# Attention items: a third score bank, one shared bank for the first key tile, and the values' results copied by ScalarE

### What is the reference?

```python
# x: (2, 4096, 2048); HQ, HKV, HD, WIN = 16, 4, 128, 512
scores = einsum('bhnqd,bhnkd->bhnqk', qb, kb) / hd
band = (ki >= qi + 1) & (ki <= qi + W)          # each query sees the last 512 keys
scores = where(valid, scores, neg)
probs = softmax(scores, axis=-1)
out = einsum('bhnqk,bhnkd->bhnqd', probs, vb)
...
x = layernorm(x + attn(x) @ Wo)
x = layernorm(x + ffn(x))       # silu(x @ Wg.T) * (x @ Wu.T) @ Wd.T, weights dequantized
```

### What was edited?

The scores of an item now lie in one of three banks, by n % 3, with the four later key tiles as one matmul of 512 columns; the first key tile goes to a fourth bank, which all items share. So item n waits for the exponential of item n-3, and its first key tile for the fold of item n-1. The order of the key tiles in the transposed probabilities moves by one block, and with it which of the two multiplies comes first. The reciprocal of an item is taken two items later, not one. The copy of the values' results to `attn` goes from VectorE to ScalarE, ahead of the exponential of the same step.

```diff
@@ -158,7 +158,7 @@
         st_y = sem("st_y")
         pe_p, pe_sc, pe_pv, pe_q = sem("pe_p"), sem("pe_sc"), sem("pe_pv"), sem("pe_q")
         pe_wo, pe_m, pe_wd, pe_dt, pe_f = (sem("pe_wo"), sem("pe_m"), sem("pe_wd"), sem("pe_dt"), sem("pe_f"))
-        ve_p, ve_min, ve_rec, ve_pv = sem("ve_p"), sem("ve_min"), sem("ve_rec"), sem("ve_pv")
+        ve_p, ve_min, ve_rec, ac_pv = sem("ve_p"), sem("ve_min"), sem("ve_rec"), sem("ac_pv")
         ve_fold, ve_part = sem("ve_fold"), sem("ve_part")
         po_nm = sem("po_nm")
         ld_pt = [sem(f"ld_pt{i}") for i in range(8)]
@@ -289,7 +289,7 @@
                 g, qt = m // 8, m % 8
                 t.wait_ge(ve_part, 2 * m + 2)
                 if m >= 2:
-                    t.wait_ge(ve_pv, m - 1)
+                    t.wait_ge(ac_pv, m - 1)
                 for b in range(5):
                     vo = 512 * (qt + b) + 128 * g
                     mm = t.matmul(bank(6 + m % 2), vT[:, vo:vo + 128],
@@ -307,7 +307,7 @@
                 elif j < 6:
                     t.wait_ge(ve_wo, wpos(0, j + 2) + 1)
                 else:
-                    t.wait_ge(ve_pv, 25 + j)
+                    t.wait_ge(ac_pv, 25 + j)
                 for h in range(HQ):
                     mm = t.matmul(bank(j), attn[:, T * h + 128 * j:T * h + 128 * j + 128],
                                   wo[b % 2][:, 512 * h:512 * h + 512], start=(h == 0), stop=(h == HQ - 1))
@@ -318,28 +318,28 @@
             for n in range(NIT + 16):
                 if n < NIT:
                     g, qt, hh = n // 32, (n // 4) % 8, n % 4
-                    if n < 2:
-                        t.wait_ge(ve_p, 29 + n)
-                        t.wait_ge(ac_p, 13 + n)
+                    if n == 0:
+                        t.wait_ge(ve_p, 29)
+                        t.wait_ge(ac_p, 14)
+                    if n == 2:
+                        t.wait_ge(ve_p, 30)
                     if n >= 16 and qt % 4 == 0:
 
                         t.wait_ge(ac_q, 4 * (n // 16 - 1) + hh + 1)
-                    if n >= 2:
-                        t.wait_ge(ac_exp, n - 1)
+                    if n >= 3:
+                        t.wait_ge(ac_exp, n - 2)
                     ql = qT[g % 2][:, T * hh + 128 * qt:T * hh + 128 * qt + 128]
                     kb = TK * g + 128 * qt
-                    sc = ps[n % 2]
-
-                    kl = kT[:, kb:kb + 640].rearrange("p (b q) -> p b q", b=5)
-                    t.matmul(sc[:, 256:512].rearrange("p (b q) -> p b q", b=2), ql, kl[:, 0:5:4, :],
-                             start=True, stop=(qt >= 4))
-                    if qt < 4:
-                        t.matmul(sc[:, 256:384], idn[:, :], msk[:, 0:128], start=False, stop=True)
-                    mm = t.matmul(sc[:, 512:896], ql, kT[:, kb + 128:kb + 512], start=True, stop=(qt >= 3))
+                    sc, far = bank(n % 3), bank(3)[:, 0:128]
+                    t.matmul(sc, ql, kT[:, kb + 128:kb + 640], start=True, stop=(qt >= 3))
                     if qt < 3:
                         mw = 128 * (3 - qt)
-                        mm = t.matmul(sc[:, 512:512 + mw], idn[:, :], msk[:, 128:128 + mw],
-                                      start=False, stop=True)
+                        t.matmul(sc[:, 0:mw], idn[:, :], msk[:, 128:128 + mw], start=False, stop=True)
+                    if n >= 1:
+                        t.wait_ge(ve_fold, n)
+                    mm = t.matmul(far, ql, kT[:, kb:kb + 128], start=True, stop=(qt >= 4))
+                    if qt < 4:
+                        mm = t.matmul(far, idn[:, :], msk[:, 0:128], start=False, stop=True)
                     mm.then_inc(pe_sc, 1)
                 if n >= LAG and n % 4 == LAG % 4 and n - LAG < NIT - 4:
                     values((n - LAG) // 4)
@@ -595,13 +595,6 @@
                 v.wait_ge(pe_p, 40 + hh + 1)
                 v.tensor_scalar(qT[0][:, T * hh:T * hh + 512], bank(hh), -1.0 / HD, None,
                                 ALU.mult).then_inc(ve_p, 1)
-            def attn_out(m):
-                g, qt = m // 8, m % 8
-                v.wait_ge(pe_pv, m + 1)
-                out = attn[:, T * 4 * g:T * 4 * g + 4 * T].rearrange("p (h q) -> p h q", h=4)
-                v.tensor_copy(out[:, :, 128 * qt:128 * qt + 128],
-                              bank(6 + m % 2).rearrange("p (h q) -> p h q", h=4)).then_inc(ve_pv, 1)
-
             def add_wo(b, j):
                 if b == 0:
                     v.wait_ge(ld_xr0[j], 16)
@@ -611,42 +604,41 @@
                 sl = Sx[j][:, 512 * b:512 * b + 512]
                 v.tensor_tensor(sl, sl, bank(j if b > 0 else 4 + j % 2), ALU.add).then_inc(ve_wo, 1)
 
-            def own_keys(m):
+            def far_keys(m):
 
                 for r in range(4):
                     v.wait_ge(ld_pt[4 * (m % 2) + r], 16 * (m // 2 + 1))
-                v.tensor_tensor(pT[m % 3][:, 2048:2560], pT[m % 3][:, 0:512], prt[:, 0:512],
+                if m >= 3:
+                    v.wait_ge(pe_pv, m - 2)
+                v.tensor_tensor(pT[m % 3][:, 0:512], pT[m % 3][:, 2048:2560], prt[:, 512:1024],
                                 ALU.mult).then_inc(ve_part, 1)
 
-            def far_keys(m):
+            def own_keys(m):
                 v.wait_ge(ve_part, 2 * m + 1)
-                v.tensor_tensor(pT[m % 3][:, 0:512], pT[m % 3][:, 0:512], prt[:, 512:1024],
+                v.tensor_tensor(pT[m % 3][:, 2048:2560], pT[m % 3][:, 2048:2560], prt[:, 0:512],
                                 ALU.mult).then_inc(ve_part, 1)
 
             v.wait_ge(ld_msk, 64)
             for n in range(NIT + 14):
                 if n < NIT:
-                    sc = ps[n % 2]
+                    sc, far = bank(n % 3), bank(3)[:, 0:128]
                     v.wait_ge(pe_sc, n + 1)
-                    v.copy_predicated(sc[:, 384:512], ltr[:, :], sc[:, 256:384]).then_inc(ve_fold, 1)
+                    v.copy_predicated(sc[:, 384:512], ltr[:, :], far).then_inc(ve_fold, 1)
+                if n >= PLAG and n % 4 == PLAG % 4 and n - PLAG < NIT:
+                    far_keys((n - PLAG) // 4)
+                if n < NIT:
+                    v.wait_ge(ve_fold, n + 1)
+                    v.tensor_reduce(mins[n % 8][:, :], sc, AX.X, ALU.min).then_inc(ve_min, 1)
                 if n >= PLAG and n % 4 == PLAG % 4 and n - PLAG < NIT:
                     own_keys((n - PLAG) // 4)
-                if n < NIT:
-                    v.wait_ge(ve_fold, n + 1)
-                    v.tensor_reduce(mins[n % 8][:, :], sc[:, 384:896], AX.X, ALU.min).then_inc(ve_min, 1)
-                if n >= PLAG and n % 4 == PLAG % 4 and n - PLAG < NIT:
-                    far_keys((n - PLAG) // 4)
-                if 1 <= n < NIT + 1:
-                    m = n - 1
+                if 2 <= n < NIT + 2:
+                    m = n - 2
                     v.wait_ge(ac_exp, m + 1)
                     v.reciprocal(rec[m % 8][:, :], sums[m % 8][:, :]).then_inc(ve_rec, 1)
-                if n > LAG and n % 4 == (LAG + 1) % 4 and n - LAG - 1 < NIT - 4:
-                    attn_out((n - LAG - 1) // 4)
                 if n >= 117 and n % 4 == 1:
                     add_wo(0, (n - 117) // 4)
             add_wo(1, 0)
             add_wo(1, 1)
-            attn_out(NIT // 4 - 1)
             add_wo(0, NQT - 1)
 
             for j in range(NQT):
@@ -978,7 +970,18 @@
                 s.wait_ge(pe_p, 40 + hh + 1)
                 s.activation(qT[0][:, T * hh:T * hh + 512], bank(hh), AF.Copy, bias=0.0,
                              scale=-1.0 / HD).then_inc(ac_p, 1)
-            for n in range(NIT):
+            def attn_out(m):
+                g, qt = m // 8, m % 8
+                s.wait_ge(pe_pv, m + 1)
+                out = attn[:, T * 4 * g:T * 4 * g + 4 * T].rearrange("p (h q) -> p h q", h=4)
+                s.copy(out[:, :, 128 * qt:128 * qt + 128],
+                       bank(6 + m % 2).rearrange("p (h q) -> p h q", h=4)).then_inc(ac_pv, 1)
+
+            for n in range(NIT + 14):
+                if n > LAG and n % 4 == (LAG + 1) % 4 and n - LAG - 1 < NIT - 4:
+                    attn_out((n - LAG - 1) // 4)
+                if n >= NIT:
+                    continue
                 if n >= 4 and n % 4 == 0 and n <= 4 * NQU:
                     u = n // 4 - 1
                     h, tt = qunit(u)
@@ -988,8 +991,10 @@
                 s.wait_ge(ve_min, n + 1)
                 if n >= NPR:
                     s.wait_ge(ld_pt[n % 8], 16 * (n // 8))
-                s.activation(prb[n % NPR][:, :], ps[n % 2][:, 384:896], AF.Exp, bias=mins[n % 8][:, :],
+                s.activation(prb[n % NPR][:, :], bank(n % 3), AF.Exp, bias=mins[n % 8][:, :],
                              scale=-1.0, accum_out=sums[n % 8][:, :]).then_inc(ac_exp, 1)
+
+            attn_out(NIT // 4 - 1)
 
             def spill(j):
 
@@ -1243,7 +1248,7 @@
                 if m >= 3:
                     sy.wait_ge(pe_pv, m - 2)
```

(2 more changed lines are left out.)

### Where does the old version spend its time?

The page is one execution under the profiler, slowest core; times in us unless marked ns, Lnnn a source line. Parts: engine busy times, 40 slices in busy tenths (PEclk is TensorE's granted clock), DMA queues, the critical chain, the costliest instruction groups (busy, mean ns, idle before and its releaser), DMA issues.

```text
span 1669.1 us, 24371 instructions; the slowest of 8 cores (1658.9 to 1669.1 us)
## 1 busy us (share of the span) xinstructions
PE 1617.3 (97%) x7580; PEld 733.1 (44%) x7580; DVE 988.6 (59%) x1793; ACT 432.2 (26%) x629; POOL 293.4 (18%) x463
## 2 busy tenths in 40 slices
PE   7999999899899999999999999999999999999997
PEld 2444444443344444444444444444444444444443
DVE  1227777744777777877803331687777677344555
ACT  1025555401442333233211011233332332000022
POOL 6014444521010100101000000101001011011143
PEclk9999999999999999999999999999999999999999
DMA  9977788768997454544458767654545445897123
GB/s 140 161 127 120 114 127 135 142 126 163 176 198 181 79 95 81 100 78 86 93 119 178 143 128 164 128 101 78 93 82 100 78 86 97 178 219 128 26 89 114
DMA packets 146445, 202.40 MB, mean 121 GB/s; under 512 B 93456, under 2 KB 95760, under 8 KB 145296
## 3 DMA queue, kind: packets, MB, share of 16 engines
q0 software_dynamic: 41152, 136.33, 47.3%
q1 hardware_dynamic: 103440, 55.86, 14.8%
q10 hardware_dynamic: 1728, 8.65, 1.3%
HBM read 282.59 MB, written 25.17 MB: 184 GB/s over the span
## 4 chain that ended last, share of the span: by engine, by line
PE 87%; issue 4%; DVE 4%; DMA 3%; ACT 1%; POOL 1%; DVEq 0%; ACTq 0%; POOLq 0%
PE ps L400 46%; PE ps L470 22%; PE ps L497 5%; PE ps L312 3%; PE ps L295 2%; PE ps L359 2%; DMA wo<-wo_bs 2%; PE ps L259 2%; DVE mins L636 1%; DVE ps L631 1%; PE ps L376 1%; DMA xo<-x_own 1%; PE ps L250 1%; PE ps L271 1%; PE ps L283 1%
## 5 line engine op out<-in xcount | busy, mean ns | idle before, releaser
L470 PE MATMUL ps<-wd,ht 128*128 128x512 bf16 x1664 | 359.5, 379 | 0.7 <-DVE wd L560 0.7
L470 PEld LDWEIGHTS ps<-wd,ht 128*128 128x128 bf16 x1664 | 162.7, 98 | 197.3 <-issue 1.5
L400 PE MATMUL ps<-yT,cmb 128*128 128x512 f16 x1024 | 228.6, 382 | 4.2 <-DVE yT L703 4.2
L400 PE MATMUL ps<-yC,cmb 128*128 128x512 f16 x1024 | 226.2, 379 | 0.0
L400 PE MATMUL ps<-yA,raw 128*128 128x512 f16 x1024 | 226.2, 379 | 0.0
L1145 POOL DMA_DIRECT2D raw<-wg_is x64 | 34.0, 531 | 697.6 <-PE ps L400 599.1
L400 PEld LDWEIGHTS ps<-yT,cmb 128*128 128x128 f16 x1024 | 100.7, 98 | 126.9 <-issue 7.7
L400 PEld LDWEIGHTS ps<-yC,cmb 128*128 128x128 f16 x1024 | 100.2, 98 | 120.8
L400 PEld LDWEIGHTS ps<-yA,raw 128*128 128x128 f16 x1024 | 100.2, 98 | 120.8
L1002 ACT ACTIVATE raw<-raw 128x2048 f16<-128x2048 f16 x64 | 121.7, 1903 | 53.8 <-DMA raw<-wg_is 51.8
L560 DVE TENSOR_SCALAR wd<-wd 128x2048 bf16<-128x2048 bf16 x52 | 35.6, 692 | 166.8 <-DMA wd<-wd_bs 166.8
(11 more groups left out here) (121 smaller groups left out, 1778.3 us busy)
## 6 DMA issues: line engine op xcount, KB each, us to landing
raw<-wg_is POOLq DMA_DIRECT2D x64, 512.0 KB, 5.0
raw<-wu_is POOLq DMA_DIRECT2D x64, 512.0 KB, 7.2
wd<-wd_bs POOLq DMA_DIRECT2D x52, 512.0 KB, 6.9
wq<-wq_os POOLq DMA_DIRECT2D x16, 512.0 KB, 36.4
wo<-wo_bs POOLq DMA_DIRECT2D x16, 512.0 KB, 6.7
Sx<-x_res POOLq DMA_DIRECT2D x32, 256.0 KB, 6.3
ybk<-y1s SPq DMA_DIRECT2D x32, 256.0 KB, 7.3
y1s<-ybk SPq DMA_DIRECT2D x32, 256.0 KB, 7.2
```

The lines of the kernel that those rows point to most:

```text
L400: mm = t.matmul(bank((14 * p + x) % 8), w[:, 128 * k:128 * k + 128], y[:, 512 * k:512 * k + 512], start=(k == 0), stop=(k == 7))
L470: mm = t.matmul(bank(j), hcols((4 * s + c) % HALF, 128 * j, 128), wd[w % 4][:, 512 * c:512 * c + 512], start=(n == 0 and c == 0), stop=(n ...
```

### How fast was the old version?

| | before |
|---|---|
| median of 3 runs | 1672.02 us (1669.28 to 1672.23) |
| profiled execution | 1670.62 us, span 1669.1 us on its slowest core |
| spans of the 8 cores | 1658.9 to 1669.1 us |
| TensorE busy | 1617.3 us, 97% |
| VectorE busy | 988.6 us, 59% |
| ScalarE busy | 432.2 us, 26% |
| GpSimd busy | 293.4 us, 18% |
| chain that ended last, TensorE's share | 87% |

### What happened to the run time?

Change in run time: -0.69%.

The kernel takes 1659.80 us (median of 4 runs) where the one before takes 1671.29 us (4 runs): 11.5 us less. The ratio, 0.9931 with a 95% interval of 0.9911 to 0.9950, leaves out the one run of the four (1932.68 us) in which one die had a granted clock of 0.83 to 0.85. The profiled execution took 1659.73 us.

The account below looks back on a forecast made before the run. It took the attention items to be bound by a loop of waits between engines, none full: of about 26 us of TensorE waiting 8 to 10 stay and 16 go, so 1672 - 16 = 1656 us, range 1646 to 1669.

Parts of the forecast that it names:

- The loop: Attention items: no engine is full; TensorE waits about 26 us for the exponential two items back; third bank eases it.
- VectorE's relief: Attention items: VectorE loses the values' copy to ScalarE, 21.6 us or 0.67 us per four items.
- What stays of the waiting: In attention, 8 to 10 of 26 us stay: multiplies delay a fold, 0.2 to 0.3 us per four items.
- TensorE goes on without a break: Behind the attention items TensorE runs on unbroken, so the 16 us saved there reaches the kernel's end.
- The way to slower: Attention items: later reciprocal delays transposes; if eight probability buffers set pace, 0.2 us per item, about 1698 us; slower 0.11.

### Why was the prediction right, and where it was too high?

The forecast was 16 us less (1656 us, from 1646 to 1669); 11.5 us came. The main cause is the third score bank: put in with its shared bank for the first key tile, but without the ScalarE copy and the later reciprocal, it takes the kernel to 1659.33 us, 12.0 us less than before, as much as the whole change.

- **The loop.** The prediction held that no engine is full in the attention items, and that TensorE waits until the exponential two items back has freed its bank. Right: with the third bank its waits for the exponential fall from 18.0 to 0.6 us or less, and the stretch from the first to the last minimum from 214.2 to 201 us.
- **VectorE's relief: it brought nothing.** The prediction counted the copy's 21.6 us leaving VectorE among what helps. The copy moved alone, with two banks, gave a ratio of 0.9999 (0.9989 to 1.0009). It did stand on the loop: in one item of four it held back the fold, with it the minimum and the exponential that TensorE waited for. Without it the fold started 0.54 us behind the item's scores and not 1.07 us, but the multiply behind the fold then started beside GpSimd's product and took 0.85 us and not 0.43, so that the minimum started 1.62 us behind the scores in both kernels. With three banks the same is seen. With the copy on VectorE the fold and the minimum behind it start 0.54 us apart in the item that has the multiply between them; with the copy on ScalarE, 1.08 us, because the multiply takes 0.78 instead of 0.43 us. So 0.54 us is lost where a copy was saved whose slot had been 0.59 us. That is not all that makes the relief worthless there: with the multiply moved behind the minimum, clear of the product (417 ns), the items still took 199.9 us against 201.3, and TensorE still waited 5.8 to 6.3 us for folds. The collision is read from the timelines; no run had two banks, the copy moved and the multiply clear of the product. The timeline of the changed kernel has the second case with three banks (the first was 202.91 to 203.45 us in the kernel with the bank alone):

```profile
201.01 0.30 DVE L626 COPY_PREDICATED ps<-ltr,ps 128x128 f32<-128x128 uint16 x1
...
201.20 0.69 POOL L1123 TENSOR_SCALAR prb<-prb,rec 128x512 bf16<-128x512 bf16 x1 [1.40 <-DVE rec L637]
201.39 0.78 DVE L613 TENSOR_TENSOR pT<-pT,prt 128x512 bf16<-128x512 bf16 x1
...
202.09 0.68 DVE L631 TENSOR_REDUCE mins<-ps 128x1 f32<-128x512 f32 x1
...
202.74 0.38 PE L334 MATMUL ps<-kT,qT 128*128 128x512 bf16 x1
...
203.09 0.27 DVE L626 COPY_PREDICATED ps<-ltr,ps 128x128 f32<-128x128 uint16 x1
...
203.51 0.22 PE L340 MATMUL ps<-kT,qT 128*128 128x128 bf16 x1 [0.39 <-DVE ps L626]
...
203.71 0.77 PEld L295 LDWEIGHTS ps<-pT,vT 128*128 128x128 bf16 x5
203.74 1.02 PE L295 MATMUL ps<-pT,vT 128*128 128x512 bf16 x4
...
206.22 0.30 DVE L626 COPY_PREDICATED ps<-ltr,ps 128x128 f32<-128x128 uint16 x1 [0.94 <-PE ps L340]
```

- **What stays of the waiting: mis-sized.** Of about 26 us the prediction let 8 to 10 stay, for the multiplies that push a fold back, and took 16 off. The items became 12.9 us shorter in the mean. Counted on core 3 from start to start of the matmuls, by what each step exceeds its usual length, and so without the modelled ends, TensorE lost 29.7 us before and 16.2 us after: 11.4 us in front of the first key tile's matmul and 4.8 us right behind it. The difference, 13.5 us, is what that core's items became shorter by. With the bank alone it lost 16.6 us, much the same. The term left out is the second half of the lock-step: with one shared bank TensorE can be only one fold ahead, so the burst of values' products cannot be worked in advance. The rows above show one round of it: L340, the matmul of the first key tile, waits for a fold that the multiplies held back, then the products (L295) leave VectorE idle for 0.94 us. The profile shows the first as 0.39 us; in truth L340 starts 0.77 us behind the item's first matmul (L334) and L295 0.23 us behind L340, where 0.21 and 0.06 us would do: 0.73 us lost in this round. (In the half of the rounds that have masks the loss is smaller.) With the products moved ahead of that matmul its wait for the fold was 0.0 us, TensorE lost 7.4 us on core 3, the items took 192.5 us and the kernel 1650.70 us. So 8.8 us of the items was this order alone.
- **"TensorE goes on without a break".** Not quite. From the last minimum to the feed-forward part it was 103.0 us before and 106.5 us after, means of eight cores. The cores differ (100.3 to 107.1 us before, 102.2 to 108.1 after). Of the 3.5 us between the means, 2.2 us are a longer wait for the last block of the output weights: on the eight cores it was 0 to 4.2 us before (mean 2.0) and 1.7 to 5.4 us after (mean 4.2). On the slowest core of each profile the account is -11.4 us in the items (214.2 to 202.8) and +0.8 us behind them (107.1 to 107.9). Whether the shorter items cause the longer wait is open: with the copy alone, and items as long as before, the stretch was 105.0 us; with the bank alone 103.7 us.
- **The way to slower.** The prediction named the transposes: a later reciprocal delays them, and eight buffers of probabilities might set the pace. It did not come; at most a trace of it did. ScalarE waited for a transpose on three of the eight cores, 0.8 to 4.6 us in all, and the two cores with most of it (2.4 and 4.6 us) had items of 202.8 and 202.2 us against 200.6 to 200.8 us on five others. With the reciprocal one item behind again the items took 200.9 us and the kernel 1659.66 us, the same.

### What carries over to other kernels?

Where two engines wait on each other by turns and neither is full, count how many items one may be ahead of the other: a third buffer was worth 12.0 us here, and taking 21.6 us of work from one of the two engines nothing, since a collision took back what it gave. A buffer that is shared between items brings the lock-step back on a smaller scale; then look for a burst on one engine that can be moved into the very place where that engine waits (8.8 us of the items, 7 to 9 us of the kernel, for moving five matmuls ahead of one). Before work is taken off an engine, see what that moves next to what: the freed slot here brought a multiply beside another engine's product.

### What did the runs show of the hardware?

- A VectorE multiply of two operands in SBUF and a GpSimd product get in each other's way, and the one that started second took longer. The multiply behind a product that had started 0.19 us earlier took 0.78 us; away from the product its mean was 417 ns. The other way round comes twice on each core of the changed kernel; once on core 3 (timeline, start and length):

```profile
205.48 0.43 DVE L613 TENSOR_TENSOR pT<-pT,prt 128x512 bf16<-128x512 bf16 x1
205.59 0.88 POOL L1123 TENSOR_SCALAR prb<-prb,rec 128x512 bf16<-128x512 bf16 x1 [1.58 <-DVE rec L637]
```

  Here the product takes 0.88 us, not 0.69. The Trainium skill, "SBUF — State Buffer", section "Who interferes with whom", states that a VectorE instruction with two SBUF inputs contends with a GpSimd instruction that reads SBUF, and that the issue order decides which of them blocks. The trace agrees with it in both orders, 0.78 against 0.43 us and 0.88 against 0.69 us.
- A wait of TensorE can cost more than the wait. The values' products behind a matmul that had waited started 0.23 us after it, against 0.06 us for the next matmul in the flow, and their weights were loaded at 203.71 us, after the waiting matmul had started at 203.51 us. The products have two semaphore waits of their own in the program, and the trace has those two instructions at 203.53 and 203.63 us, also behind the start of the waiting matmul. In the rounds in which a mask's matmul, which has no wait of its own, came next, it started 0.06 us after the matmul that had waited. So the extra time goes with the waits that stand behind the first one; no run took them out. The Trainium skill, "TensorE: Matmul & The Clock Gate", section "Architectural detail: the array is 16× 32×32, not 1× 128×128", has TensorE's queue pull weight loads ahead of matmuls in flight; in the flow the trace agrees (weights loaded at 200.47 us for a matmul that starts at 200.68), but none were pulled ahead of this waiting matmul.
- Waits of up to 0.16 us in front of a matmul are not shown, since the modelled end (379 ns for 512 columns) lies that much behind the place at which the next may start (217 ns). The kernel with the bank alone showed 0.2 us of waits for the fold and took as long for the items as the changed one (201.1 and 200.7 us), with 6.6 us on the same core.
